# Attention passes in half groups of two tiles, with two lanes of running maxima and sums

### What is the reference?

```python
def transformer_conv(x, src, dst, edge_attr, Wq, bq, Wk, bk, Wv, bv, We, Ws, bs):
    q = x @ Wq + bq
    e = edge_attr @ We
    k = x[src] @ Wk + bk + e
    v = x[src] @ Wv + bv + e
    score = jnp.sum(q[dst] * k, axis=-1) / jnp.sqrt(d)
    m = jax.ops.segment_max(score, dst, num_segments=n)
    a = jnp.exp(score - m[dst])
    denom = jax.ops.segment_sum(a, dst, num_segments=n)
    alpha = a / denom[dst]
    out = jax.ops.segment_sum(alpha[:, None] * v, dst, num_segments=n)
    return out + x @ Ws + bs
h = jax.nn.relu(transformer_conv(x, ...))
out = transformer_conv(h, ...)
```

### Which lines change?

A half group of H = 2 tiles gets a bucket of its own, and a group is two half groups, which may belong to different buckets. Each half group of a group is a lane with its own running maximum (`ref_old`, `ref_new`, `max_new`), `fade` and `faded`; lane 0 stores into `OUT`, lane 1 into `rest`, and each stores its reference into `lane_ref`. At the end of a pass the two lanes are brought to their common maximum and added. The tables of group buckets, first tiles and caps are laid out by half groups.

```diff
@@ -27,7 +27,10 @@
 SLOTS4 = 4
-NG = -(-((EDGES + NT * (S - 1)) // S) // 2) * 2
+LANES = 2
+H = G // LANES
+NH = -(-((EDGES + NT * (H * P - 1)) // (H * P)) // LANES) * LANES
+NG = NH // LANES
...
@@ -260,12 +264,13 @@
         wgt = sb("wgt", [P, 2, G])
-        ref_old = sb("ref_old", [P, 2])
-        ref_new = sb("ref_new", [P, 2])
-        ref2 = sb("ref2", [P, 2, 2], bf16)
-        max_new = sb("max_new", [P, 2])
-        fade = sb("fade", [P, SLOTS4])
-        faded = sb("faded", [P, 2, NV])
+        ref_old = sb("ref_old", [P, 2, LANES])
+        ref_new = sb("ref_new", [P, SLOTS4, LANES])
+        ref2 = sb("ref2", [P, 2, LANES, 2], bf16)
+        max_new = sb("max_new", [P, 2, LANES])
+        fade = sb("fade", [P, SLOTS4, LANES])
+        faded = sb("faded", [P, 2, LANES, NV])
+        lane_out = [OUT, rest]
...
@@ -463,8 +469,10 @@
             e.wait_ge(sems[g.ring], g.uses * (16 * n) + (before + 1) * 16 * n)
-        def bucket_of(e, q, g):
-            return e.value_load(bucket[q.key][0:1, ds(g.k, 1)], min_val=0, max_val=NT - 1)
+        def buckets_of(engine, g):
+            return nc.values_load_multi_w_load_instructions(
+                half_bucket[0:1, ds(g.k * LANES, LANES)], engines=[engine], min_val=0, max_val=NT - 1,
+                skip_runtime_bounds_check_because="a half group's bucket counts the later buckets that begin at or before it")[1]
@@ -776,7 +784,7 @@
                             last = mm(banks(0)[:, j * q.K:(j + 1) * q.K], OHT[:, g.ring, tile(j)],
-                                      node3[:, ds(b * (3 * q.K) + part_ * q.K, q.K)],
+                                      node3[:, ds(b[j // H] * (3 * q.K) + part_ * q.K, q.K)],
@@ -784,8 +792,9 @@
                     for j in range(G):
-                        last = mm(banks(6 + g.par)[:, 0:NV], OHW[:, g.ring, tile(j)], xg[:, g.ring, j, VAL:XW_],
-                                  start=(j == 0), stop=(j == G - 1))
+                        lane = j // H
+                        last = mm(banks(6 + g.par)[:, lane * NV:(lane + 1) * NV], OHW[:, g.ring, tile(j)],
+                                  xg[:, g.ring, j, VAL:XW_], start=(j % H == 0), stop=(j % H == H - 1))
@@ -793,7 +802,7 @@
                         for part_ in range(2):
-                            last = mm(banks(3)[:, j:j + 1], OHT[:, g.ring, tile(j)], ref2[:, g.par, part_:part_ + 1],
+                            last = mm(banks(3)[:, j:j + 1], OHT[:, g.ring, tile(j)], ref2[:, g.par, j // H, part_:part_ + 1],
@@ -812,7 +821,7 @@
                 def step(at):
-                    b = bucket_of(pe, q, at(1)) if at(1) else None
+                    b = buckets_of(mybir.EngineType.PE, at(1)) if at(1) else None
...
@@ -1180,8 +1192,10 @@
                     wait_done(act, q.acc, g, back=SLOTS4)
-                    A(fade[:, g.ring:g.ring + 1], ref_new[:, g.par:g.par + 1], ACT.Exp, scale=-1.0,
-                      bias=ref_old[:, g.par:g.par + 1]).then_inc(q.fade.sem, 1)
+                    for lane in range(LANES):
+                        last = A(fade[:, g.ring, lane:lane + 1], ref_new[:, g.ring, lane:lane + 1], ACT.Exp, scale=-1.0,
+                                 bias=ref_old[:, g.par, lane:lane + 1])
+                    last.then_inc(q.fade.sem, 1)
@@ -1194,11 +1208,14 @@
                 def store(g):
-                    b = bucket_of(act, q, g)
+                    b = buckets_of(mybir.EngineType.Activation, g)
                     act.nop(nofuse=True)
-                    A(OUT[:, ds(b * NV, NV)], faded[:, g.par, :], ACT.Copy).then_inc(q.stored.sem, 1)
+                    for lane in range(LANES):
+                        A(lane_ref[:, lane, ds(b[lane], 1)], ref_new[:, g.ring, lane:lane + 1], ACT.Copy)
+                        last = A(lane_out[lane][:, ds(b[lane] * NV, NV)], faded[:, g.par, lane, :], ACT.Copy)
+                    last.then_inc(q.stored.sem, 1)
@@ -1288,11 +1305,15 @@
             def regroup(k):
-                t = act.value_load(bucket[0][0:1, ds(k, 1)], min_val=0, max_val=TILES)
-                A(group_src[:, ds(k * G, G)], meta1[:, ds(t, G), M_SRC], ACT.Copy)
-                A(group_a[:, ds(k * G, G)], meta1[:, ds(t, G), M_A], ACT.Copy)
-                A(group_lo[:, ds(k * G, G)], wide_lo[:, ds(t, G)], ACT.Identity, bias=bucket_shift[:, ds(k, 1)])\
-                    .then_inc(s_regroup, 1)
+                t = nc.values_load_multi_w_load_instructions(
+                    half_tile[0:1, ds(k * LANES, LANES)], engines=[mybir.EngineType.Activation], min_val=0, max_val=TILES,
+                    skip_runtime_bounds_check_because="the first tiles of half groups are clamped when they are written")[1]
+                for lane in range(LANES):
+                    to, of = ds(k * G + lane * H, H), ds(t[lane], H)
+                    A(group_src[:, to], meta1[:, of, M_SRC], ACT.Copy)
+                    A(group_a[:, to], meta1[:, of, M_A], ACT.Copy)
+                    last = A(group_lo[:, to], wide_lo[:, of], ACT.Identity, bias=bucket_shift[:, ds(k * LANES + lane, 1)])
+                last.then_inc(s_regroup, 1)
@@ -1312,6 +1333,8 @@
                 attention(passes[3 + i])
+                act.wait_ge(s_apart[0], i + 1)
+                A(lane_share, lane_ref, ACT.Exp).then_inc(s_apart[1], 1)
@@ -1456,21 +1480,21 @@
                dve.wait_ge(s_tile[1], 2)
-                bucket_f, base_f = (banks(0)[:, c * P:c * P + NG] for c in (0, GC))
-                V.tensor_scalar(bucket[0][:, :], base_f[0:1, :], float(TILES), None, ALU.min)
-                V.tensor_copy(bucket[1][:, :], bucket_f[0:1, :])
-                link(V.tensor_scalar(bucket_shift[:, :], bucket_f, -2.0 * P, None, ALU.mult))
-                V.memset(cap[1][:, 0:1], 0.0)
-
-                link(V.tensor_tensor(cap[1][:, 1:NG], bucket_shift[:, 1:NG], bucket_shift[:, 0:NG - 1], ALU.is_equal))
-                link(V.tensor_scalar(cap[1][:, 1:NG], cap[1][:, 1:NG], NO_BOUND, None, ALU.mult))
-                link(V.tensor_scalar(cap[1][:, :], cap[1][:, :], NEW_BUCKET, None, ALU.add))
+                bucket_f, base_f = (banks(c)[:, 0:NH] for c in range(2))
+                V.tensor_scalar(half_tile, base_f[0:1, :], float(TILES), None, ALU.min)
+                V.tensor_copy(half_bucket, bucket_f[0:1, :])
+                link(V.tensor_scalar(bucket_shift, bucket_f, -2.0 * P, None, ALU.mult))
+                V.memset(cap[:, 0:LANES], 0.0)
+
+                link(V.tensor_tensor(cap[:, LANES:NH], bucket_shift[:, LANES:NH], bucket_shift[:, 0:NH - LANES], ALU.is_equal))
+                link(V.tensor_scalar(cap[:, LANES:NH], cap[:, LANES:NH], NO_BOUND, None, ALU.mult))
+                link(V.tensor_scalar(cap, cap, NEW_BUCKET, None, ALU.add))
@@ -1808,8 +1832,9 @@
                 if attention:
-                    V.memset(ref_new[:, :], 0.0)
-                    V.memset(faded[:, :, :], 0.0)
+                    V.memset(ref_new[:, :, :], 0.0)
+                    V.memset(faded[:, :, :, :], 0.0)
+                    V.memset(lane_ref, NEW_BUCKET)
@@ -1837,19 +1862,25 @@
                     wait_done(dve, q.stored, g, back=2)
-                    V.scalar_tensor_tensor(faded[:, g.par, :], faded[:, 1 - g.par, :], fade[:, g.ring:g.ring + 1],
-                                           banks(6 + g.par)[:, 0:NV], ALU.mult, ALU.add).then_inc(q.acc.sem, 1)
+                    for lane in range(LANES):
+                        last = V.scalar_tensor_tensor(
+                            faded[:, g.par, lane, :], faded[:, 1 - g.par, lane, :], fade[:, g.ring, lane:lane + 1],
+                            banks(6 + g.par)[:, lane * NV:(lane + 1) * NV], ALU.mult, ALU.add)
+                    last.then_inc(q.acc.sem, 1)
                 def maxima(g):
-                    pm = slice(g.par, g.par + 1)
                     dve.nop(nofuse=True)
-                    V.tensor_tensor_reduce(out=sm, in0=banks(4 + g.par), in1=pen[:, g.par, :],
-                                           scale=1.0, scalar=ref_old[:, pm], op0=ALU.add, op1=ALU.max,
-                                           accum_out=max_new[:, pm]).then_inc(q.mn.sem, 1)
+                    for lane in range(LANES):
+                        of = slice(lane * H * P, (lane + 1) * H * P)
+                        last = V.tensor_tensor_reduce(
+                            out=sm[:, of], in0=banks(4 + g.par)[:, of], in1=pen[:, g.par, of], scale=1.0,
+                            scalar=ref_old[:, g.par, lane:lane + 1], op0=ALU.add, op1=ALU.max,
+                            accum_out=max_new[:, g.par, lane:lane + 1])
+                    last.then_inc(q.mn.sem, 1)
...
@@ -1887,7 +1918,8 @@
                     wait_done(dve, q.ro, g, back=1)
-                    V.tensor_tensor(ref_new[:, g.par:g.par + 1], ref2[:, g.par, 0:1], ref2[:, g.par, 1:2],
+                    wait_done(dve, q.stored, g, back=SLOTS4)
+                    V.tensor_tensor(ref_new[:, g.ring, :], ref2[:, g.par, :, 0], ref2[:, g.par, :, 1],
@@ -1899,8 +1931,8 @@
```

(53 more changed lines are left out.)

### Where does the old version spend its time?

The page is one execution under the profiler, slowest core; times in us unless marked ns, Lnnn a source line. Parts: engine busy times, 40 slices in busy tenths (PEclk is TensorE's granted clock), DMA queues, the critical chain, the costliest instruction groups (busy, mean ns, idle before and its releaser), DMA issues.

```text
span 6153.1 us, 153041 instructions
## 1 busy us (share of the span) xinstructions
PE 4335.8 (70%) x34809; PEld 3724.4 (61%) x34828; DVE 4199.3 (68%) x13075; ACT 2583.7 (42%) x8398; POOL 4187.5 (68%) x4299
## 2 busy tenths in 40 slices
PE   2543799998666666653333335888888788898887
PEld 2322799998655555533333334777777677777776
DVE  7999777777666666644434446777777667777776
ACT  0322788886333333331111113444444444444443
POOL 0576666664777777737777775777777657777774
PEclk7666555555555555565555555555555555555555
DMA  3333455554222222211111112111111311111113
GB/s 128 117 105 102 121 137 138 139 136 105 43 41 41 41 41 41 37 55 26 26 26 26 26 26 26 26 26 26 26 26 26 23 25 26 26 26 26 26 26 22
DMA packets 595916, 328.85 MB, mean 53 GB/s; under 512 B 222328, under 2 KB 529585, under 8 KB 595820
## 3 DMA queue, kind: packets, MB, share of 16 engines
q0 software_dynamic: 137024, 129.39, 12.4%
q1 hardware_dynamic: 444972, 189.53, 11.8%
q10 hardware_dynamic: 13824, 8.78, 0.5%
HBM read 245.12 MB, written 82.18 MB: 53 GB/s over the span
## 4 chain that ended last, share of the span: by engine, by line
POOL 27%; issue 23%; PE 17%; DVE 12%; DMA 9%; SPq 9%; ACT 1%; DVEq 1%; POOLq 0%; ACTq 0%
POOL xg L575 26%; SPq L652 8%; DMA xg<-conv_nodes,gidx 7%; PE PS L787 5%; PE PS L778 3%; DVE qT_all L1527 2%; DVE qT_all L1528 2%; PE PS L1001 1%; PE PS L768 1%; PE PS L810 1%; PE PS L898 1%; SPq L659 1%; PE PS L796 1%; DMA big<-edges_by_source 1%; DMA xg<-relation_nodes,gidx 1%
## 5 line engine op out<-in xcount | busy, mean ns | idle before, releaser
L575 POOL DMA_INDIRECT xg<-conv_nodes,gidx x1808 | 1708.6, 945 | 651.3 <-issue 464.9
L552 POOL DMA_INDIRECT edges_by_destination<-row,slot_i x810 | 880.9, 1087 | 604.4 <-ACT slot_i L1068 373.6
L575 POOL DMA_INDIRECT xg<-relation_nodes,gidx x832 | 785.3, 944 | 342.2 <-issue 247.5
L575 POOL DMA_INDIRECT xg<-source_part,gidx x832 | 805.1, 968 | 292.6 <-issue 252.3
L1832 DVE TENSOR_TENSOR OUT<-OUT,PS 128x65 f32 (+1 forms) x1664 | 370.1, 222 | 763.7 <-PE PS L1001 542.1
L787 PE MATMUL PS<-xg,sort_b 128*128 128x66 f32 x3616 | 879.4, 425 | 3.5 <-DVE sort_b L1914 3.5
L1001 PE MATMUL PS<-xg,sort_b 128*128 128x64 f32 x1664 | 408.6, 427 | 642.6 <-DMA xg<-relation_nodes,gidx 328.4
L787 PEld LDWEIGHTS PS<-xg,sort_b 128*128 128x128 f32 x3616 | 813.3, 330 | 43.5 <-issue 31.4
L1001 PEld LDWEIGHTS PS<-xg,sort_b 128*128 128x128 f32 x1664 | 370.6, 328 | 681.2 <-issue 640.8
L898 PE MATMUL PS<-qT_all,xg 128*128 x3024 | 729.2, 423 | 42.7 <-DVE xg L1742 41.5
L898 PEld LDWEIGHTS PS<-qT_all,xg 128*128 128x128 f32 x3024 | 688.9, 333 | 57.9 <-issue 56.9
(11 more groups left out here) (348 smaller groups left out, 8762.0 us busy)
## 6 DMA issues: line engine op xcount, KB each, us to landing
big<-edges_by_source SPq DMA_DIRECT2D x1512, 64.0 KB
edges_by_source<-sort_a SPq DMA_DIRECT2D x125, 320.0 KB, 3.0
xg<-conv_nodes,gidx POOLq DMA_INDIRECT x1808
edges_by_destination<-feat SPq DMA_DIRECT2D x1, 15688.0 KB, 44.5
rows<-edges_by_destination SPq DMA_DIRECT2D x208, 74.0 KB
xg<-source_part,gidx POOLq DMA_INDIRECT x832
xg<-relation_nodes,gidx POOLq DMA_INDIRECT x832
edges_by_destination<-row,slot_i POOLq DMA_INDIRECT x810
```

What stands on the lines that cost most here:

```text
L552: pool.indirect_dma_start(out=t_edge1[:, :], in_=row1[:, j, c * RF:(c + 1) * RF], in_offset=None, out_offset=bass.IndirectOffsetOnAxis(ap= ...
L575: pool.indirect_dma_start(out=xg[:, g.ring, j, cols], out_offset=None, in_=table[:, :], in_offset=bass.IndirectOffsetOnAxis(ap=gidx[:, g.r ...
```

### What were the times without the change?

| | |
|---|---|
| median of 3 runs | 6157.23 us (6154.38 to 6161.17) |
| profiled execution, its own time | 6154.88 us |
| its span, first to last instruction | 6153.1 us |
| PE, DVE, ACT, POOL busy | 4335.8, 4199.3, 2583.7, 4187.5 us |
| share of the chain that ended last | POOL 27%, issue 23%, PE 17%, DVE 12%, DMA 9%, SPq 9% |
| stretch 4000 to 4900 us (attention, first pass): PE, DVE, ACT, POOL busy | 797.10, 684.62, 415.16, 677.16 us |
| granted TensorE clock in that stretch | 0.50 |

### What was expected?

The prediction took GpSimd's issuing of gathers, 4.99 us a group of four tiles, to bound the attention passes. It summed 6157 - 120 (fewer groups) + 17 (ring allowance) + 16 (merges) = 6070 us, range 6040 to 6140 us.

### Faster or slower?

Run time went down by 1.5%.

| | before | after |
|---|---|---|
| median | 6155.81 us (4 runs, 6153.62 to 6161.17) | 6065.53 us (4 runs, 6061.44 to 6090.65) |
| profiled execution, its own time | 6154.88 us | 6064.16 us |
| its span | 6153.1 us | 6062.3 us |
| gather issues in the two attention passes | 1808 | 1712 |
| PE, DVE, ACT, POOL busy | 4335.8, 4199.3, 2583.7, 4187.5 us | 4265.3, 4251.6, 2878.2, 4108.3 us |

The ratio of the times is 0.9854, with a 95% interval of 0.9829 to 0.9878: the kernel became about 90 us faster.

What follows compares the result with a forecast made beforehand.

Steps and rivals of the forecast that it cites:

- The mechanism of the forecast: Attention passes: GpSimd's issuing of gathers bounds a group of four tiles at 4.99 us, so fewer groups save time.
- two terms that were too large: Attention passes and their ends: +17 us allowed for the nearly tight ring, +16 us for both merges.
- Twelve groups less in each pass: Both attention passes: 226 groups fall to 214, 24 x 4.99 us, so -120 us.
- The second lane's work on VectorE and ScalarE: Each attention group: VectorE adds 0.45 us within 0.86 us of waiting, ScalarE 1.0 within 1.1; mostly off the path.
- An allowance of 0.04 us a group: Attention passes: ring of four slots nearly tight, so 428 x 0.04 us, +17 us.
- The merge with the clearing: Each pass's end: second scaling, addition, clearing and ten or so small operations, about 8 us; +16 us for both.
- The strongest way to end slower: Attention groups: ScalarE delays indices, ring sets pace; 0.35 us a group, +150 us, about 6203 us; slower by over 0.2%: 0.08.

### Why was the prediction right?

The main cause of the outcome is that each attention pass issues 48 gathers less, at a pace that GpSimd's issue of gathers sets: 904 issues became 856 in each of two passes. With one lane kept and the count alone cut from 226 to 214 groups of four gathers (six of them without edges in both kernels), each pass took 59.9 us less from its first to its last gather issue, 119.8 us in both, which is 96 issues at 0.944 + 0.304 us. With both lanes kept, the count put back to 226 and the reads of groups without edges spread over different rows, the passes took 1138.9 and 1141.6 us against 1138.7 and 1138.2 before, and the kernel 6170.6 us, within 0.3% of the kernel before. And with one gather of four left out, the kernel before fell by 412 us, so it was the gathers that held the pace; that it was their issue and not their transfer is read from the trace of the kernel before, in which GpSimd idles only 146.6/481 = 0.30 us ahead of an issue while the DMA engines are busy 0.14 of the time.

By the traces the 90.8 us are -119.8 us for the issues, +9.0 in the passes, +11.7 behind them and +8.3 ahead of them. The mechanism of the forecast held; that its sum came out within 5 us is partly luck, since two terms that were too large stood against one that was missing.

Point by point:

- The forecast said 6070 us, with 6040 to 6140; measured were 6065.5 us.
- Twelve groups less in each pass, 24 x 4.99 = 120 us: held, 119.8 us when tested alone.
- The second lane's work on VectorE and ScalarE fits into idle time: held. The pace stayed at 4.99 us a group; VectorE's wait for gathered rows shrank from 0.86 to 0.63 us a group, ScalarE's wait ahead of the indices from 1.10 to 0.81 us. The work was put too high: 0.45 us a group for VectorE, whose busy time grew by (498.9 - 460.5)/120 = 0.32 us, and 1.0 us for ScalarE, whose busy time grew by (346.1 - 279.6)/120 = 0.55 us while its register work ahead of the stores fell from 0.48 to 39.3/120 = 0.33 us.
- An allowance of 0.04 us a group, 17 us in all, because 16.5 us of GpSimd's idle time ended at freshly written indices and the ring of four gather slots was therefore called nearly tight: this step was wrong. Those were 54 gaps of the usual 0.30 us; the writes were merely the last event seen before them, and held nothing up. With three gathers of four the ring let the one-lane kernel run at 4.08 us a group, with TensorE busy for 398.70 of 400 us. The passes gave back 4.4 and 4.6 us, 9.0 us in all with the clearing of the second lane, more than half of it at the start of a pass, where VectorE first clears the second lane's sums (1.43 us) and the ring fills: the longest time from one issue's start to the next there was 5.8 to 7.8 us in the six passes of the three one-lane traces with all gathers, and 8.2 to 10.2 us in the six passes of the three two-lane traces with all gathers. The rest was not traced to a cause.
- The merge with the clearing, 8 us a pass: right in kind. The merge alone measured 6.3 and 5.4 us more behind the passes; the clearing, 1.43 us, falls into the passes and is in the 9.0 us above. Together that is 7.7 and 6.8 us.
- Not forecast: 7.3 us in the first gather pass, which the change does not touch (1060.9 us before, 1068.2 after). It is most of the 8.3 us ahead of attention and offset the terms that were too large.
- Not forecast: the second lane's work on TensorE. It is hidden at 4.99 us a group, but once one gather of four is left out the kernel takes 4.30 us a group with two lanes and 4.08 with one. The forecast priced register work on ScalarE alone.
- The strongest way to end slower, ScalarE's writes delaying the indices until the ring sets the pace, did not come: ScalarE keeps 0.81 us a group.

### What carries over to other kernels?

Where one engine issues at a fixed cost per item and is never idle but for its own issue gaps, count the items: rounding to a finer grain removed 5% of them and that was worth their issue time, 59.9 us a pass. The work added on other engines was free here because it stayed under the next limit, and a quick way to find that limit is to leave out one item of the bounding kind: here it stood at 4.08 us, not at the 4.66 us that a sum over the chain of waits gave, because that chain contains waiting of its own. Padding items need reads that are spread over rows: late in a pass, a padded group that gathers one row 512 times took 6.4 us, a full one 4.99.

### What did the runs show of the hardware?

- Gathers in which all 128 indices name one row, many such gathers one after another, keep the DMA engines busy 0.88 of the time at 20 GB/s, against 0.10 to 0.14 at 26 GB/s for different rows, and a group of four then takes about 6.4 us instead of 4.99. The issue on GpSimd stays at 0.94 us. Why the reads are slow (the memory or the path to it) is not shown. The changed kernel still has six such groups in each pass, and spreading their reads there was not tried; with one lane and 214 groups, making the last six empty instead of full made a pass 3 us longer and the stretches behind the passes 6.5 us longer each (46.3 to 52.8 between them).
- The running maximum over half the columns costs more than half: 0.481 us for 256 columns, 0.749 for 512. The two of a group overlap in part, the second starting about 0.40 us after the first, so together they keep VectorE busy for 106.5/120 = 0.89 us instead of 0.75.
- In the first gather pass, whose instructions are the same, GpSimd's issues took 803.6 us before and 808.8 after, with 68 and 95 issues over 1.0 us. All four traces of kernels with two lanes show a pass of 1062.8 to 1068.2 us, all four with one lane 1057.4 to 1060.9. The layout of tiles in on-chip memory differs between them, but that this is the cause was not tried and stays open.
- The same stage of 50 TensorE matmuls took 22 us at a granted clock of 1.00 and 39 us at 0.53 in two executions of two-lane kernels, after 19.2 to 19.3 us without work for TensorE and 25 short matmuls in both. Such a stage is enough for most of the 18 to 29 us by which executions of one kernel scatter here; what decides the level in it is not shown.
